# A new order of score, maximum and weighing work in the attention heads of a decoder layer

## The diff under test

The order of the heads' work is made anew. The 11 steps of a pair are taken in seven phases that weigh 1, 2, 1, 2, 1, 2 and 2 steps (the last pair: 2, 2, 2, 2, 3), each after the scores of as many steps as the phase before weighed; maxima units are spread 3, 3, 3, 3, 3, 4, 3 over them. Five maxima units of the pair after the next stand ahead of the first step instead of eight, so the preludes hold 27 instead of 30. The transpose of the maxima and that of the results stand at fixed places, ahead of a weighing. Which head's score product comes first in a step now follows from the maximum before it, so that the two halves alternate.

```diff
--- before.py
+++ after.py
@@ -99,9 +99,13 @@
 MBANKS = 3
 MAXES = NMU * HB
 ERING = 4
-AHEAD = 8
-ROW_AFTER = (4, 6)
+AHEAD = 5
+ROW_AFTER = 3
 BEHIND = 4
+GROUPS = (1, 2, 1, 2, 1, 2, 2)
+MAX_GROUPS = (3, 3, 3, 3, 3, 4, 3)
+LAST_GROUPS = (2, 2, 2, 2, 3)
+ROW_GROUP = 4
 LATER = 2
 
 
@@ -115,61 +119,69 @@
 
 
 FIRST_PARTS = [("v", 1, 4), ("qc1", 0, 4), ("q1", 0, 4), ("k1", 0, 4),
-               ("qf0", 0, 4), ("qf0", 1, 4), ("qf1", 0, 3), ("qf1", 1, 3)]
+               ("qf0", 0, 3), ("qf0", 1, 3), ("qf1", 0, 3), ("qf1", 1, 2)]
 PARTS = {"v": 2, "qf0": 2, "qf1": 2, "qf2": 2, "qf3": 2, "kf2": 2}
 
 
 def heads_order():
 
 
-    maxima = []
-    for p in range(PAIRS):
-        maxima += [("max", p, m) for m in range(MAXES)]
-    for p in range(PAIRS):
-        at = maxima.index(("max", p, MAXES - 1)) + 1 + (ROW_AFTER[p % 2] if p + 1 < PAIRS else 0)
-        maxima.insert(at, ("row", p, 0))
-
-    def take(count, border=False):
-        taken = []
-        while maxima and (count or maxima[0][0] == "row") and (border or maxima[0] != ("row", PAIRS - 1, 0)):
-            count -= maxima[0][0] == "max"
-            taken.append(maxima.pop(0))
+    maxima = [("max", p, m) for p in range(PAIRS) for m in range(MAXES)]
+
+    def take(count):
+        taken = maxima[:count]
+        del maxima[:count]
         return taken
+
+    def issued():
+        return PAIRS * MAXES - len(maxima)
 
     order = []
     for name, part, count in FIRST_PARTS:
         order += take(count)
+        if issued() == MAXES + ROW_AFTER:
+            order.append(("row", 0, 0))
         order.append(("part", name, part))
-    order += take(MAXES + AHEAD - sum(count for _, _, count in FIRST_PARTS))
-    turns, late = [], []
-    steps = PAIRS * NU
-    for k in range(0, steps + BEHIND, 2):
-        weighed = late + [m for m in (k - BEHIND, k - BEHIND + 1) if m >= 0]
-        late = []
-        if turns:
-            order.append(turns.pop())
-        for m in weighed:
-            if m % NU == 0 and m and order[-1] == ("keep", m // NU - 1, 0):
-                late.append(m)
-                continue
-            order.append(("weigh", *divmod(m, NU)))
-            if m % NU == NU - 1:
-                order.append(("keep", m // NU, 0))
-                turns.append(("turn", m // NU, 0))
-        order += take(1)
-        if k < steps:
-            order.append(("exp", *divmod(k, NU)))
-        order += take(HB)
-        if k + 1 < steps:
-            order.append(("exp", *divmod(k + 1, NU)))
-        order += take(1, True)
-        order += [("weigh", *divmod(m, NU)) for m in late]
-        late = []
-    assert not maxima
-    return order + [("part", "qf2", 0)] + turns + [("part", "qf2", 1)]
+    order += take(MAXES + AHEAD - issued())
+    steps, begun, weighed = PAIRS * NU, 0, 0
+    for p in range(PAIRS):
+        last = p + 1 == PAIRS
+        for g, size in enumerate(LAST_GROUPS if last else GROUPS):
+            new = min(weighed + BEHIND, steps) - begun
+            for n in range(new):
+                order += take(int(n % 2 == 0 or new > 2))
+                order.append(("exp", *divmod(begun, NU)))
+                begun += 1
+                order += take(1)
+            if g or p:
+                order += take(MAX_GROUPS[g] - 2 - (new > 1))
+            if g == 0 and p:
+                order.append(("turn", p - 1, 0))
+            if g == ROW_GROUP and not last:
+                assert issued() >= min((p + 2) * MAXES, PAIRS * MAXES)
+                order.append(("row", p + 1, 0))
+            order += [("weigh", *divmod(m, NU)) for m in range(weighed, weighed + size)]
+            weighed += size
+        order.append(("keep", p, 0))
+    assert not maxima and begun == steps and weighed == steps
+    return order + [("part", "qf2", 0), ("turn", PAIRS - 1, 0), ("part", "qf2", 1)]
 
 
 ORDER = heads_order()
+
+
+def first_heads():
+
+    first, head = {}, 0
+    for kind, p, n in ORDER:
+        if kind == "max":
+            head = n % HB
+        elif kind == "exp":
+            first[p, n] = 1 - head
+    return first
+
+
+FIRST_HEAD = first_heads()
 
 
 
@@ -809,7 +821,7 @@
                 rows = [slice(a * HROW, (a + 1) * HROW) for a in range(HB)]
                 w = int(n >= NSELF)
                 neg = [minus[at, w:w + 1].broadcast_to([HROW, P]) for at in rows]
-                turned = range(HB - 1, -1, -1)
+                turned = range(HB) if FIRST_HEAD[p, n] == 0 else range(HB - 1, -1, -1)
                 if n < NSELF:
                     for j, col in EXP_SELF[n]:
                         w = T - j * P
```

## What the kernel has to compute

```python
att = jnp.einsum('bhqd,bhkd->bhqk', q, k) * scale
att = jnp.where(causal[None, None], att, -jnp.inf)
y = jnp.einsum('bhqk,bhkd->bhqd', jax.nn.softmax(att, axis=-1), v)
attc = jnp.einsum('bhqd,bhkd->bhqk', qc, kc) * scale
y = y + jnp.einsum('bhqk,bhkd->bhqd', jax.nn.softmax(attc, axis=-1), vc)
```

## Where the time went without the edit

| | |
|---|---|
| time, median of 3 runs | 2243.49 us (2241.81 to 2243.59) |
| the profiled execution's span | 2240.8 us |
| PE busy | 2155.1 us (96%) |
| PEld busy | 1349.3 us (60%) |
| DVE busy | 1364.8 us (61%) |
| ACT busy | 1100.7 us (49%) |
| POOL busy | 367.4 us (16%) |
| mean granted TensorE clock | 0.994 |

### Its profile

One profiled execution on the slowest core, in us unless ns is written; L12 is line 12 of the kernel. 1 busy time (PEld: TensorE's weight loads), 2 busy tenths in 40 slices (PEclk: granted clock), 3 DMA queues, 4 the chain that ended last, 5 costly groups with the idle time before them and its releaser, 6 DMA issues. The chain is left out here.

```text
span 2240.8 us, 51067 instructions
## 1 busy us (share of the span) xinstructions
PE 2155.1 (96%) x16290; PEld 1349.3 (60%) x16291; DVE 1364.8 (61%) x3905; ACT 1100.7 (49%) x1680; POOL 367.4 (16%) x628
## 2 busy tenths in 40 slices
PE   8999999999999999999999999999999999799998
PEld 4555555556455555555555555565556455599997
DVE  2588358844784468645883588358844785354454
ACT  1267525761477237722774267525762477233332
POOL 1011111111111111111111111111111111122222
PEclk9999999999999999999999999999999999899999
DMA  7440035102610162005400450035102610755553
GB/s 239 158 167 25 1 110 204 47 2 86 226 49 2 65 224 72 2 11 208 141 2 11 153 173 25 1 108 204 48 2 86 226 49 1 245 186 179 177 182 110
DMA packets 115762, 235.74 MB, mean 105 GB/s; under 512 B 19614, under 2 KB 42655, under 8 KB 113344
## 3 DMA queue, kind: packets, MB, share of 16 engines
q1 hardware_dynamic: 112112, 224.23, 29.9%
q0 software_dynamic: 3408, 8.41, 1.0%
HBM read 154.04 MB, written 73.17 MB: 101 GB/s over the span
## 5 line engine op out<-in xcount | busy, mean ns | idle before, releaser
L1221 ACT ACTIVATE es<-ps 128x1024 f32<-128x1024 f32 (+1 forms) x704 | 665.0, 984 | 241.4 <-PE ps L826 178.7
L1432 DVE TENSOR_REDUCE craw<-ps 128x1 f32<-128x512 f32 x1024 | 636.0, 683 | 95.7 <-PE ps L790 93.9
L790 PE MATMUL ps<-hk,hq 64*128 64x512 f32 x1024 | 382.6, 449 | 13.3 <-DVE craw L1428 5.6
L824 PE MATMUL ps<-hq,hk 64*128 64x512 f32 x1024 | 323.1, 436 | 2.2 <-ACT es L1221 2.2
L826 PE MATMUL ps<-mrow,minus 64*128 64x512 f32 x1024 | 285.6, 390 | 0.0
L1428 DVE CUSTOM_DVE_ANT_0 ps<-ps,causal 128x512 f32<-128x512 f32 (+3 forms) x512 | 235.7, 519 | 74.7 <-PE ps L787 74.3
L790 PEld LDWEIGHTS ps<-hk,hq 64*128 64x128 f32 x1024 | 173.8, 184 | 177.3 <-DVE craw L1432 119.1
L856 PE MATMUL ps<-es,vca 128*17 128x256 f32 x4096 | 276.7, 382 | 1.1
L678 POOL TENSOR_SCALAR_AFFINE_SELECT es<-es 128x256 f32<-128x256 f32 x256 | 99.0, 406 | 619.6 <-ACT es L1221 619.4
L1751 ACT ACTIVATE hT<-ph,b1s 128x128 f32<-128x128 f32 x312 | 89.0, 368 | 183.3 <-PE ph L1714 183.3
L826 PEld LDWEIGHTS ps<-mrow,minus 64*128 64x128 f32 x1024 | 165.4, 185 | 10.6
(11 more groups left out here) (210 smaller groups left out, 2833.4 us busy)
## 6 DMA issues: line engine op xcount, KB each, us to landing
w1s<-in_w1T SPq DMA_DIRECT2D x39, 1024.0 KB, 5.4
hk<-scr_kc SPq DMA_DIRECT2D x64, 512.0 KB, 5.1
scr_kc<-staged SPq DMA_DIRECT2D x16, 1024.0 KB, 4.2
scr_qc<-staged SPq DMA_DIRECT2D x32, 512.0 KB, 4.5
scr_q<-staged SPq DMA_DIRECT2D x32, 512.0 KB, 5.3
hq<-scr_qc SPq DMA_DIRECT2D x56, 256.0 KB, 4.5
hq<-scr_q SPq DMA_DIRECT2D x56, 256.0 KB, 4.2
hk<-scr_k SPq DMA_DIRECT2D x56, 256.0 KB, 4.6
```

Source lines behind the costliest of these rows:

```text
L790: last = mm(pb, hq[i][at, T + t * P:T + (t + 1) * P], hk[i][at, T + half * BANK:T + (half + 1) * BANK], start=True, stop=True)
L824: mm(pb[a], hk[i][rows[a], T + j * P:T + (j + 1) * P], hq[i][rows[a], T:2 * T], start=True, stop=False)
L1221: nc.scalar.activation(es[:, k % ERING, :].rearrange("p (a c) -> p a c", a=HB)[:, :, 0:w], eslot[k % 2][:].rearrange("p (a c) -> p a c", a ...
L1432: last = v.reduce_max(craw[p % 2][:, t, a:a + 1, 1 + half], pb, AX.X)
```

## A guess before measuring

TensorE's instruction order was taken to set the heads' time. Turns +0.47, empty half slots 0 to 0.69 and bank waits -0.50 us a pair gave -2 to +37 us, taken as +15: 2258 us, range 2228 to 2284.

## On the chip

Run time went up by 0.58%.

The changed kernel takes 2256.16 us (median of 4 runs, 2255.2 to 2257.01) against 2243.54 us for the kernel before (4 runs); the ratio is 1.0058 with a 95% interval of 1.0046 to 1.007. It is slower by 12.6 us (0.6%, and clear of the spread of the runs), that is 1.6 us for each of the eight sequences.

The account below looks back on a forecast made before the run.

Parts of the forecast that it names:

- Turns between scores and weighing: TensorE, heads' phases: a turn there and back costs about 0.31 us; 1.5 more turns add 0.47 us a pair.
- Odd ends: Six of seven phases have an odd number of score products, so up to six half slots stay empty, 0 to 0.69 us.
- Waits for banks that VectorE reads: Old order's fourth maximum waits 0.09 us a phase for a bank VectorE reads; its removal returns 0.50 us a pair.
- the waits would shrink: Waits at the longer own-key maxima, which the prediction's rows don't price, should shrink too; no separate size given.
- The preludes lose three maxima, which I take as nothing: Work ahead of the pairs: three maxima move from the preludes to the loop, counted as no change in time.
- The sum: Net pair change over 7 pairs and 8 sequences: -2 to +37 us, taken as +15 us with own-key waits shrinking.
- The foretold change of a pair: Each of seven pairs with new phases: turns plus empty half slots less the fourth maximum's wait, -0.03 to +0.66 us.
- The strongest other way: VectorE's backlog sets the pair: losing its 0.20 us pauses saves at most 1.1 us a pair; half gives 2213 us.

## Afterwards

### Why the direction and the size came out, though three steps of the sum were wrong

**The main cause of the measured loss is a wait that the prediction did not have.** The changed kernel is 12.6 us slower than the one before because its third maximum behind the transpose of the row maxima stands for the bank that ScalarE still copies from. In the trace the score part of that phase is 2.12 us where its products need 1.14, and TensorE's idle time for these copies is 31.3 us in all. With two maxima in that phase instead of four, and the other two put into its neighbours, the kernel took 2214.23 us: 41.9 us less than the changed kernel, and 28.5 us less than the one before (ratio 0.9872). So the plan of seven phases as such is a gain, and the wait turns it into a loss.

In the kernel before, the same bank was met in the same way (the oldest of three is used next), but the third maximum came just as the copies ended, for 0.09 us. Now one step is weighed behind the transpose and not two (0.44 us less), and the copies begin 1.22 us after the transpose in place of 0.88. The traces show both; no run took them apart. The Trainium skill, "PSUM — Partial Sum Buffer", section "PSUM bank collisions raise a hardware error", says why such a wait can't be left out: the chip doesn't arbitrate between TensorE's write and another engine's read of one bank, so the bank must be guarded by a semaphore. No run here let the two meet.

**Turns between scores and weighing: priced about right.** The prediction took 0.22 us for beginning the scores and 0.09 us for beginning to weigh, and 1.5 more turns a pair. After the change weighing one step takes 0.55 us, against 0.54 in the trace of before. With VectorE's reductions cut to half in the kernel before and in the order without the row wait, a pair lasts 15.63 and 15.81 us. The old one still holds a 0.55 us wait for the row copies; without it the two differ by what turns and odd ends cost together, about 0.73 us a pair, where the same prices give 0.93. In the trace the weight loads stand still for 0.42 us before the first score product behind a weighing, while within a score part loads run ahead. By the Trainium skill, "TensorEngine Tiling (Array Packing)", section "Key Properties", changing the tiling mode drains TensorE; the trace agrees in that a turn there and back has a price, 0.31 us.

**Odd ends: nearly the full price.** The prediction said that in six phases of a pair, whose score products are odd in number, up to six half slots stay empty, 0 to 0.69 us. A score part of one step and three maxima, seven products, takes 1.07 to 1.12 us, where three and a half slots would be 1.03 and four are 1.14. A fourth maximum put into a phase that had eleven products left it as long as it was (1.69 and 1.72 us).

**Waits for banks that VectorE reads: undersized.** The prediction gave the old order 0.09 us a phase, 0.50 us a pair, read from one phase with context maxima alone. Cutting every reduction to half in the kernel before made a pair 0.99 us shorter (16.62 to 15.63 us) although a 0.55 us wait for the row copies came up in it, which was hidden before: the old waits were about 1.5 us a pair. About 1.0 us of this went with the context reductions (cut alone, they made a pair 0.43 us shorter with that same 0.55 us wait in it), much of it in phases that hold a transpose as well (with the transpose of the results a score part fell from 2.47 to 2.02 us), and the other 0.56 with the reductions over own keys, whose score parts were 1.93 us, not 1.60. For these the prediction said that the waits would shrink, and gave no price of their own. This is what the seven phases win back, and what makes the order with the row wait removed the fastest that computes everything.

**"The preludes lose three maxima, which I take as nothing": wrong.** In one sequence the stretch from the first maximum to the first step became 1.54 us shorter, 12 us for eight sequences. With every reduction cut to half the difference between an old and a new prelude is only 0.6 us (21.02 and 20.40), so most of it hangs on VectorE's work there. The pairs behind lose 3.19 us a sequence, 26 us.

**The sum.** Foretold were +15 us, measured +12.6. The foretold change of a pair, -0.03 to +0.66 us, held the measured one (0.40 us from transpose to transpose, 0.47 over six pairs), but by errors that cancel: a row wait of 0.98 us in its phase not seen, bank waits undersized by about 1 us. That the kernel became slower at all is luck for the prediction, since without the wait that it missed the change is a gain of 28.5 us; and that the total came so near is luck once more, since 12 us of the loss in the pairs come back in the preludes, which it had at nothing.

**The strongest other way** in the prediction was that VectorE's backlog and not the turns sets a pair, with 2213 us. The changed kernel did not do this. The order without the row wait does go that way, at 2214 us: there the waits for VectorE that the old order had (1.5 us a pair) outweigh the turns and odd ends. That the two figures agree is chance in part, as some 12 of its 28.5 us are the preludes'.

What stays open: the last pair, which has no maxima left, became 0.25 us longer a sequence (11.36 to 11.61), 2 us in all. In the order with the row wait removed it is as long, so the cause is another; no run was made on it. The runs with short reductions are single ones, and differences of a few us between them are not to be leaned on.

### What to carry to other kernels

When a list of work is regrouped, follow each buffer of a small ring by hand through the new order, above all the entries that a third engine frees: one slow reader (here four copies of 1.15 us behind two exponentials) is harmless or costs 0.85 us a pair, by whether two or four users come next. Price the waits of the old order over a whole period of its pattern, not over one phase of it, since a regrouping removes just these. A wait of some tenths of a microsecond doesn't show as idle time of a pipelined TensorE: look at the weight loads, measure start to start and compare with the number of slots. And when the change moves the events that you measure between, cut the stretches where both kernels have done the same work: here two neighbouring stretches of 15.10 and 18.17 us were the same pace, ten steps and twelve.

### What the runs showed of the hardware that was not expected

Seven score products in two half-height streams take nearly as long as eight (1.12 and 1.14 us), and eleven with a twelfth added stayed at 1.7 us, so here the slots count in pairs. A gap of about 0.27 us between score products (1.92 against 1.65 us for the same products) stood in no idle column of TensorE, only as 0.23 us ahead of a weight load. Halving the columns of a context reduction took it from a mean of 683 to 421 ns; if the column work halves with them, an estimate from these two figures, about 0.16 us of each is not column work.
